# Flamingo block on one core: GpSimd's additions behind its clamps, the start of the pairs reordered, and the mean of x1 by two products of 16-bit parts

## The edit

GpSimd's `add_second(0)` and `add_first(1)` are issued behind all clamps of W2 tiles in place of ahead of the last ones. In chunk 1's FFN, weight parts 3 to 7 are made a tile or more earlier; ScalarE makes all but the first of chunk 2's high parts behind its last silu; VectorE takes the last hidden tile ahead of the low parts. TensorE's first product of each chunk waits for one block of low parts (the second for two), and at the start of the pairs the wait for the last `hidden` stands behind two products. From chunk 3 on (fronts of the pairs, six times) the mean is made of two products, of an fp16 and a bf16 part of the channel sum, that VectorE makes in the free half of `psum2`; they stand behind parts 3 and 4 of pair 4, where the fp32 product stood ahead of them. Chunk 2's own mean stays in fp32.

```diff
--- before.py
+++ after.py
@@ -62,7 +62,7 @@
                 num=8, inv=8, over=9, resid=9, mean=(11, 1), centre=10, square=11,
                 sum_var=11, var=(13, 0), rsqrt=13, norm=14, next_tok=12)
 
-SUMS_AT = {5: (0, 1), 8: (2,), 10: (3, 4), 11: (5,), 13: (6,), 14: (7,)}
+SUMS_AT = {5: (0, 1), 8: (2,), 9: (3,), 10: (4,), 11: (5,), 12: (6,), 13: (7,)}
 LATE_SUMS = {0: (8,), 1: (9,), 2: (10,), 3: (11,), 4: (12, 13), 5: (14, 15)}
 
 BETWEEN = {0: (), 1: (), 2: (10,), 3: (11,), 4: (13,), 5: (15,)}
@@ -98,6 +98,9 @@
         bv = sb("bv", [P, NB * KT, ROW], F32)
         decays = sb("decays", [P, KT, ROW], F32)
         psum2 = sb("psum2", [P, 2, TOK], F32)
+
+        sum_hi = psum2[:, 1, :].bitcast(F16)[:, 0:TOK]
+        sum_lo = psum2[:, 1, :].bitcast(BF16)[:, TOK:]
         wide = sb("wide", [P, 3, TOK], F32)
         var_eps, rstd, newton_tmp = (wide[:, i, :] for i in range(3))
         xn = sb("xn", [P, 2, KT * TOK], F32)
@@ -122,6 +125,7 @@
         gates = mats[:, 3 * P + 2 * KT:]
         minus = sb("minus", [P, P], F16)
         ones = sb("ones", [P, P], F32)
+        ones_16 = sb("ones_16", [P, P], F16)
         parts6 = sb("parts6", [P, NB * JB, 6], F32)
         moments = sb("moments", [P, NB * JB, 2], F32)
         tiny = sb("tiny", [P, 4, NB * JB], F32)
@@ -202,6 +206,7 @@
         y0_done, over_done, y_done, x1_done = sem("y0_done"), sem("over_done"), sem("y_done"), sem("x1_done")
         pair_sum, chan_sum = sem("pair_sum"), sem("chan_sum")
         stat_mean, stat_var = sem("stat_mean"), sem("stat_var")
+        part_hi, part_lo = sem("part_hi"), sem("part_lo")
         centred, squared, newton, normed = sem("centred"), sem("squared"), sem("newton"), sem("normed")
         xn_hi, xn_lo = sem("xn_hi"), sem("xn_lo")
         gate, lin, down = sem("gate"), sem("lin"), sem("down")
@@ -602,6 +607,11 @@
                 pe.wait_ge(exp_a, run.nth(KT - 1, KT))
                 pe.matmul(pst[:, :], ones[:, :], psum2[:, 0, :], start=True, stop=True).then_inc(stat_mean, 1)
 
+            def mean_of_parts(run):
+                pe.wait_ge(part_lo, run.nth_rows(0, 1))
+                pe.matmul(pst[:, :], ones_16[:, :], sum_hi, start=True, stop=False)
+                pe.matmul(pst[:, :], ones_16[:, :], sum_lo, start=False, stop=True).then_inc(stat_mean, 1)
+
             def var_full(run):
                 pe.wait_ge(chan_sum, run.nth_full(1, 2))
                 pe.wait_ge(centred, run.nth_full(1, NB))
@@ -740,15 +750,18 @@
 
                 pe.wait_ge(ring_loaded[p % 2], (run.r * (PAIRS // 2) + (p // 2 + 1 - PAIRS)) * 16)
                 if p == 0:
-                    pe.wait_ge(blocks_lo, run.nth_full(1, 4))
+                    pe.wait_ge(blocks_lo, run.nth_full(0, 4))
                 if begun:
                     pe.wait_ge(gated, Run(1).tile(SLOTS - 1))
-                    pe.wait_ge(hidden, Run(1).tile(SLOTS - 1))
                 else:
                     pe.wait_ge(acted, g * 4)
                 part(run, p, 1, 0, chain[0], True, False)
+                if p == 0:
+                    pe.wait_ge(blocks_lo, run.nth_full(1, 4))
                 part(run, p, 5, 0, fifth[0], False, False).then_inc(product[5][0], 1)
-                if not begun:
+                if begun:
+                    pe.wait_ge(hidden, Run(1).tile(SLOTS - 1))
+                else:
                     pe.wait_ge(pair_hidden, g * 3)
                 part(run, p, 1, 1, chain[1], True, False)
                 part(run, p, 5, 1, fifth[1], False, False).then_inc(product[5][1], 1)
@@ -770,12 +783,12 @@
                 if not begun:
                     pe.wait_ge(pair_hi, g * 2)
                 high_downs(run, p, 0)
-                if front and p == 4:
-                    mean_full(front_of(run))
                 for w in range(2):
                     pe.wait_ge(joined, g * 6 + (3 + w))
                     part(run, p, 3, w, fifth[w], False, True)
                     part(run, p, 4, w, chain[w], False, True).then_inc(product[4][w], 1)
+                if front and p == 4:
+                    mean_of_parts(front_of(run))
                 if front and p == 5:
                     var_full(front_of(run))
                 if begun:
@@ -789,7 +802,7 @@
                     pair(run, p, front)
 
             a, b = Run(0), Run(1)
-            pe.wait_ge(ones_set, 1)
+            pe.wait_ge(ones_set, 2)
             pe.wait_ge(mats_loaded, 16)
             mix_slots(0)
             for m in range(2):
@@ -1013,9 +1026,9 @@
                     if at(j, "norm"):
                         blocks_ready(ahead)
                         plain_hi(ahead, 0)
-                        sums_hi(ahead, 0)
-                        sums_hi(ahead, 1)
-                        plain_hi(ahead, 1)
+                sums_hi(ahead, 0)
+                sums_hi(ahead, 1)
+                plain_hi(ahead, 1)
 
             def keep_first(run, p):
 
@@ -1325,6 +1338,12 @@
                                       batch_cols(xnh[0], b)[:, 2 * m:2 * m + 2, :],
                                       ALU.subtract).then_inc(xn_lo, 1)
 
+            def sum_parts_of(run):
+                dve.wait_ge(chan_sum, run.nth_full(0, 2))
+                dve.tensor_scalar(sum_hi, psum2[:, 0, :], F16_MAX, -F16_MAX, ALU.min, ALU.max).then_inc(part_hi, 1)
+                dve.wait_ge(part_hi, run.nth_rows(0, 1))
+                dve.tensor_tensor(sum_lo, psum2[:, 0, :], sum_hi, ALU.subtract).then_inc(part_lo, 1)
+
             def centre(run):
                 dve.wait_ge(stat_mean, run.nth_full(0, 1))
                 for b in range(NB):
@@ -1482,10 +1501,10 @@
                         over(ahead)
                         for b in range(NB):
                             over_last(ahead, b)
+                    hidden_tile(run, j)
                     if j == SLOTS - 1:
                         plain_lo(ahead, 0)
                         sums_lo(ahead, 0)
-                    hidden_tile(run, j)
                     hidden_lo(run, j)
                     if at(j, "resid"):
                         residual(ahead, 0)
@@ -1575,6 +1594,8 @@
                         with_token(ahead, v, bv, scan_a, num_done, range(2, 4))
                     if front and p == 3:
                         residual(ahead, 0)
+                    if front and p == 4:
+                        sum_parts_of(ahead)
                     if front and p == 6:
                         normalise(ahead)
                     if front and p == 7:
@@ -1763,6 +1784,7 @@
                                            ALU.subtract).then_inc(pair_lo, 1)
 
             pool.memset(ones[:, :], 1.0 / D).then_inc(ones_set, 1)
+            pool.memset(ones_16[:, :], 1.0 / D).then_inc(ones_set, 1)
             pool.memset(decays[:, :, 0:2], 0.0).then_inc(pads_set, 1)
             pool.wait_ge(mats_loaded, 16)
             pool.tensor_scalar(minus[:, :], ident, -1.0, None, ALU.mult).then_inc(minus_set, 1)
@@ -1781,14 +1803,14 @@
             pool.wait_ge(rows_mm, 2 * KT)
             for j in range(0, 2):
                 hidden_lo(Run(0), j)
-            add_second(0)
-            add_first(1)
             for i in range(11, 13):
                 tile_clamp(i)
             for j in range(2, 4):
                 hidden_lo(Run(0), j)
             for i in range(13, TILES):
                 tile_clamp(i)
+            add_second(0)
+            add_first(1)
             add_third(0)
             ffn()
             pairs(Run(2, 1, 0))
```

## The program it belongs to

```python
def reference(x, ctx_2048, g_xattn, g_ffn, time_decay, time_first, W1, W2, W3):
    # x, ctx: (16, 256, 512) fp32; W1, W3: (2048, 512); W2: (512, 2048)
    x = x + tanh(g_xattn) * wkv(time_decay, time_first, layernorm(x), ctx)
    h = layernorm(x)
    h = silu(einsum('bsd,hd->bsh', h, W1)) * einsum('bsd,hd->bsh', h, W3)
    h = fwht(h)                       # Walsh-Hadamard over 2048, / sqrt(2048)
    return x + tanh(g_ffn) * einsum('bsh,dh->bsd', h, W2)

def wkv(...):                         # per batch and channel, over t, w = -exp(time_decay), u = time_first
    q = max(pp, u + k); e1 = exp(pp - q); e2 = exp(u + k - q)
    y = (e1 * aa + e2 * v) / (e1 * bb + e2)
    q2 = max(pp + w, k); aa, bb, pp = exp(pp + w - q2) * aa + exp(k - q2) * v, ..., q2
```

## Where the time went without the edit

| | |
|---|---|
| time, median of 3 runs | 1048.92 us (1047.85 to 1051.85) |
| the profiled execution | 1049.68 us, span 1047.9 us |
| TensorE matmuls busy | 992.5 us, 95% |
| VectorE busy | 802.5 us, 77% |
| ScalarE busy | 439.9 us, 42% |
| GpSimd busy | 254.5 us, 24% |
| mean granted TensorE clock | 0.991 |
| chain that ended last | PE 67%, DVE 19%, issue 6%, ACT 3%, DMA 3% |

### One profiled run, no edit

The page is one execution under the profiler, slowest core; times in us unless marked ns, Lnnn a source line. Parts: engine busy times, 40 slices in busy tenths (PEclk is TensorE's granted clock), DMA queues, the critical chain, the costliest instruction groups (busy, mean ns, idle before and its releaser), DMA issues.

```text
span 1047.9 us, 17438 instructions
## 1 busy us (share of the span) xinstructions
PE 992.5 (95%) x6922; PEld 692.4 (66%) x6988; DVE 802.5 (77%) x1304; ACT 439.9 (42%) x736; POOL 254.5 (24%) x196
## 2 busy tenths in 40 slices
PE   5759999899999999999999999999999999999998
PEld 4546444466677777777777677777777677777775
DVE  7957798999998994999679994999679994754333
ACT  6845561356144433545244433545244433522221
POOL 1433221003322223123222224122232224111111
PEclk9989999999999999999999999999999999999999
DMA  9699998675865545454635545554645533444331
GB/s 352 225 339 328 311 277 262 157 298 214 295 223 182 201 171 200 169 203 157 218 149 182 201 161 202 168 205 156 225 152 182 200 111 133 162 185 156 119 144 41
DMA packets 47042, 210.03 MB, mean 200 GB/s; under 512 B 9328, under 2 KB 26864, under 8 KB 36336
## 3 DMA queue, kind: packets, MB, share of 16 engines
q1 hardware_dynamic: 38128, 192.13, 50.4%
q0 software_dynamic: 8832, 16.78, 7.2%
HBM read 183.70 MB, written 41.97 MB: 215 GB/s over the span
## 4 chain that ended last, share of the span: by engine, by line
PE 67%; DVE 19%; issue 6%; ACT 3%; DMA 3%; POOL 0%; DVEq 0%; ACTq 0%
PE pl L712 8%; PE pl L710 8%; PE pl L711 8%; PE po L722 7%; PE po L724 7%; PE pg L710 6%; PE pg L712 6%; PE pg L711 6%; PE po L733 4%; PE po L731 3%; DMA up_sums<-w_t 3%; DVE x L1438 2%; DVE work L1611 2%; DVE bv L1291 1%; DVE eb L1287 1%
## 5 line engine op out<-in xcount | busy, mean ns | idle before, releaser
L1762 POOL TENSOR_TENSOR work<-work 128x512 bf16<-128x512 f32 x112 | 163.7, 1462 | 638.6 <-DVE work L1611 638.6
L722 PE MATMUL po<-work,w 128*128 128x512 f16 x456 | 173.2, 380 | 2.1 <-DVE x L1438 1.2
L724 PE MATMUL po<-work,w 128*128 128x512 f16 x456 | 172.8, 379 | 0.0
L1056 ACT ACTIVATE work<-work 128x256 f32<-128x256 f32 x168 | 68.4, 415 | 210.3 <-DVE work L1518 210.2
L1518 DVE TENSOR_TENSOR work<-pl,wts 128x256 f32<-128x256 f32 x168 | 65.3, 416 | 80.9 <-PE pl L712 78.1
L710 PE MATMUL pg<-wts 128*128 128x256 f16 x448 | 122.5, 273 | 4.9 <-DVE work L1518 4.9
L710 PE MATMUL pl<-xn,wts 128*128 128x256 f16 x448 | 122.4, 273 | 0.0
L711 PE MATMUL pl<-wts 128*128 128x256 bf16 x448 | 122.4, 273 | 0.0
L712 PE MATMUL pl<-wts 128*128 128x256 f16 x448 | 122.4, 273 | 0.0
L711 PE MATMUL pl<-xn,wts 128*128 128x256 bf16 x448 | 122.4, 273 | 0.0
L712 PE MATMUL pl<-xn,wts 128*128 128x256 f16 x448 | 122.4, 273 | 0.0
(11 more groups left out here) (207 smaller groups left out, 2136.4 us busy)
## 6 DMA issues: line engine op xcount, KB each, us to landing
wts<-up_stage SPq DMA_DIRECT2D x56, 2048.0 KB, 8.0
up_stage<-wts SPq DMA_DIRECT2D x8, 1024.0 KB, 10.3
up_stage<-wts SPq DMA_DIRECT2D x16, 512.0 KB, 5.8
ev<-ctx_t SPq DMA_DIRECT2D x7, 1024.0 KB, 11.4
xin<-x_t SPq DMA_DIRECT2D x7, 1024.0 KB, 6.8
bv<-x_tok SPq DMA_DIRECT2D x7, 1024.0 KB, 9.4
out_t<-x SPq DMA_DIRECT2D x7, 1024.0 KB, 5.0
wts<-up_sums SPq DMA_DIRECT2D x11, 512.0 KB, 9.0
```

The source lines that it names most:

```text
L722: pe.matmul(po[:, d, :], w2h[:, j, d * P:d * P + P], hh[:, b, :], start=start, stop=False, skip_group_check=True)
L724: pe.matmul(po[:, d, :], w2l[:, j, d * P:d * P + P], hh[:, b, :], start=False, stop=False, skip_group_check=True)
L1056: act.activation(sg[:, slot, cols], src, ACT.Silu, scale=(1.0, -1.0)[slot]).then_inc(acted, 1)
L1762: pool.tensor_tensor(hl[:, b, :], hf[:, slot, :], hh[:, b, :], ALU.subtract).then_inc(pair_lo, 1)
```

## Expected

TensorE, 95% busy and nearly always at full clock, was taken to bound the kernel. Gains 9.5 + 3 + 2.5 - 1 = 14 us, less about 1 for new small waits, gave 1035.9; predicted 1036 us, range 1029 to 1044.

## Measured

Change in run time: -0.4%.

The changed kernel took 1045.41 us (median of 12 runs, 1043.41 to 1047.16) against 1048.99 us (1047.17 to 1052.5): ratio 0.996, interval 0.995 to 0.9971. It is 3.6 us faster, where 13 us were forecast.

What follows compares the result with a forecast made beforehand.

Steps and rivals of the forecast that it cites:

- 9.5 us wait: Before chunk 1's FFN, TensorE idles 9.47 us behind a GpSimd clamp; clamps ahead of additions free it, 9.5 of 10.8 kept.
- The sums come some us later, but are read late: With GpSimd's clamps ahead of its additions, the sums in DRAM come some us later but are read late; no size given.
- VectorE was idle there as well, so the stage moves forward whole: Before chunk 1's FFN: VectorE idle too, so the stage should move forward whole, keeping 9.5 of 10.8 us.
- The way to the other side: Full DMA engines repay the 9.5 us, VectorE holds the pairs' start, mean parts cost 3 us in chunk 2: 1049 us.
- The start of the pairs: TensorE's 3.44 us idleness, released by the last hidden tile, plus 2.5 us lost at clock 0.50: 3 of 5.9 us gained.
- The mean: Two 16-bit products at 0.22 us each replace the 0.85 us fp32 product on TensorE: 0.42 us saved six times, 2.5 us.
- The extra 1 us charged for chunk 2: In chunk 2's pairs, where VectorE is full, making the mean's parts may cost TensorE 1 us.
- the two deductions of 1 us each: Taken off the gains: 1 us for the mean's parts in chunk 2's pairs, about 1 us for new small waits.

## Afterwards

### Why the prediction was wrong: the freed time ran into two DMA chains

**The main cause.** The change freed TensorE of a 9.5 us wait, as forecast, and was 10.9 us ahead at one point (a transpose began at 96.23 us in place of 107.09). Of this 3.1 us were left in the time: with GpSimd's old order put back the kernel took 1048.49 us in place of 1045.41. The rest was given back a little later, from 112 us on, where VectorE makes the first weight parts out of sums that GpSimd's DMAs add up in DRAM. SyncE loads such sums when the last addition has landed, and this load went out 7 us later than before, while VectorE came to it 10.7 us sooner. SyncE's queue and VectorE, before, then after:

```profile
99.37 2.91 SPq L422 DMA_DIRECT2D wts<-up_sums  x2
...
122.55 0.69 DVE L1457 TENSOR_SCALAR wts<-wts 128x1024 f16<-128x1024 f32 x1
```

```profile
106.42 1.65 SPq L427 DMA_DIRECT2D wts<-up_sums  x2
...
118.82 0.69 DVE L1476 TENSOR_SCALAR wts<-wts 128x1024 f16<-128x1024 f32 x1 [7.02 <-DMA wts<-up_sums]
```

The load had landed at 109.7 us before, 12.8 us ahead of its use; now it landed at 118.8, and VectorE was ready for it at 111.8. So VectorE waited 7.0 us, TensorE idled 6.3 us behind it and then ran 5 us at clock 0.50 (half of that is lost, 2.5 us). When these parts were made of data that needed no addition, with the same bytes moved but the first three loads sent from 88.25 us on, VectorE's wait went, TensorE's shrank to the 1.89 us of the kernel before, and the kernel took 1039.15 us, 6.3 us less. That shows that the wait for these sums is the cause.

**"The sums come some us later, but are read late": the step that failed.** It was said without a row. The program would have told that the sums of group 0 are read first of all, in tile 5, and the rows of the kernel before that there were only 12.8 us between landing and use: a stage that moves forward by 10.9 us leaves 1.9 us for any delay. The additions did not move forward with it. `add_second` of group 0, issued at 62.06 and 72.14 us before, now stood behind the clamps and went out from 75.56 us on. `add_third`, the last of the chain, went out no sooner and hardly later, before, then after:

```profile
86.51 1.87 POOL L1734 DMA_DIRECT2D up_sums<-up_sums  x2
```

```profile
86.60 0.89 POOL L1755 DMA_DIRECT2D up_sums<-up_sums  x1 [6.46 <-DMA up_sums<-up_sums]
```

But it landed after 19.7 us in place of 9.8. The reorder is not shown to be the cause of that: with GpSimd's old order put back and the rest of the change kept, `add_third` went out at 86.78 us and landed after 20.9, and the load of the sums at 107.78, later still than the 106.42 of the changed kernel. VectorE didn't wait there because it came to the sums only at 124.51 us. So against that kernel, which differs by the reorder alone, it is the consumer that moved, by 12.7 us, and not the sums. Why the additions landed sooner in the one profile of the kernel before is open.

**"VectorE was idle there as well, so the stage moves forward whole": wrong for the same reason.** The stage had a fixed point from outside, the chain of DMAs. The way to the other side that the prediction told (full DMA engines make the next stage wait for its loads and repay the 9.5 us) was half right: VectorE did wait for a load. But the loads themselves were not held by full engines, since loads of the same size that depend on nothing came in time; they were held by the additions ahead of them. What fullness costs the additions is seen only in part. The Trainium skill, page "DMA: Bandwidth & Descriptors", section "Queues, rings and completion order", states that each DMA engine goes round between the queues that have work, packet by packet; by that a transfer should take longer beside a busy queue. The traces agree: with three 512 KB loads sent beside them from 88.25 us on, the two `add_third` of group 0 landed after 26.5 and 24.0 us, in place of 19.7 and 17.2.

**The start of the pairs, forecast to give 3 us: it gave nothing, and cost some.** The prediction read one releaser, VectorE's last hidden tile, off a wait that had two. The weight loader's row in the kernel before names the other, the pair's first weights:

```profile
PEld pg L710 <- DMA wts<-up_stage: 3.9, 1, 3.9
```

That load, issued at 188.47 us, landed at 205.9, 1.0 us ahead of the first product at 206.93. The loads of the first two pairs, 2 MB each, land 16.8 to 18.0 us after their issue (the median of the two) in the six kernels in which the first stands behind the store of factors; and these factors need VectorE's statistics of chunk 3. So, in this order of SyncE's queue, the start could come much sooner only if those statistics did. The change moved a weight part of 1.9 us ahead of them. The stretch from the variance product of chunk 2 to a product ahead of the first mean in the pairs (181.75 to 266.62 us before) took 84.9 us before and 85.2 in the changed kernel, so nothing was gained. With GpSimd's old order put back it took 86.0, and on that order with the statistics made first again 81.6, the 3 us that were forecast; this kernel took 1045.85 us against 1048.49, 2.6 us less. That one move in a list of tiles cost as much as the mean saved. Whether it gives as much on GpSimd's new order was not run.

**The mean, forecast at 2.5 us: right.** The product went from 0.85 to 0.43 us on TensorE, six times, and VectorE's two operations (0.42 and 0.69 us) cost TensorE nothing that shows: from the product ahead of the first mean to the end the kernel before took 781.3 us and the changed one 778.9. Back in fp32 the kernel took 1049.28 us, 3.9 us more; 2.5 of them lie in the pairs, where they belong, and 1.4 ahead of them, where the mean changes nothing; their cause is open. The extra 1 us charged for chunk 2 was not seen: TensorE was 3.2 us ahead of the kernel before just ahead of that mean and 3.6 behind it (302.31 against 305.94 us). The factor agrees with the Trainium skill, page "FP8 and Floating Point Precision", section "TensorE Precision Notes", by which true fp32 goes through the array four times: 0.85 us against 0.22 for one 16-bit product of 512 columns.

**The forecast's total, with both waits away.** With the first weight parts freed of the additions and the pair's weights loaded ahead of the factors, the kernel took 1036.41 us. So two waits, 6.3 us and 2.7 us, make up 9.0 of the 9.4 us that were missed. That this comes so close to the 1036 us predicted is partly luck, as the early load is no part of the change and the terms differ. Measured between like matmuls of the profiles of this kernel and the kernel before, GpSimd's reorder gave 10.8 us by the variance product of chunk 2 (forecast 9.5), the start of the pairs 1.5 (forecast 3) and the mean 2.4 (forecast 2.5), the two deductions of 1 us each did not come, and 1.3 us were lost ahead of the first up product (63.97 us against 62.65), for which no run shows a cause.

### What to carry to other kernels

Before you credit a removed stall in full, follow forward from it every chain that does not move with the engine you freed (DMAs that depend on one another, loads behind a statistic in one queue), and compare when each result is there with when it will now be wanted. Here the chain's last addition went out at 86.6 us as before, while its consumer came 10.7 us sooner; the 12.8 us that lay between landing and use could not bear that and a slower landing too. And where a wait names one releaser, look at the weight loader's and the DMA's rows for a second one that came almost as late: making only the first faster gives no more than the distance between the two, 1.0 us here.

### What was not expected of the hardware

Additions in DRAM by GpSimd's DMAs are slow here, and how slow differs widely. The same two of 512 KB landed after 24.6 and 27.2 us in the changed kernel, after 19.4 and 26.1 with GpSimd's old order put back, and after 10.7 and 14.0 in the kernel before, each issued between 73.9 and 77.8 us, with a DMA share of 1.06 to 1.11 from 74 to 92 us; what makes the difference is open. A group of sums needs a copy and three additions, one behind the other.

Idle time of TensorE cost more than its length. After 6.3 us of it the clock was 0.50 for the 5 us from 133 to 138, and after 2.83 us it was 0.51 for the 2.7 us from 204.3 to 207.0 (both in the changed kernel). After shorter waits it can go either way: a wait of 2.01 us near 96 us left the clock at 1.00 in the changed kernel, while the same place, with 1.92 us idle in the kernel with GpSimd's old order and 2.11 us in the one with the fp32 mean, was followed by these stretches:

```profile
107.30:112.00 4.70, 4.63 (x16) 2.06 (x17) 0.92 (x1) 4.35 (x6) 0.18 (x1) 0.64 1.39 368
```

```profile
97.00:102.00 5.00, 4.80 (x17) 2.08 (x18) 1.05 (x1) 4.48 (x6) 0.00 (x0) 0.66 1.12 280
```

At clock 0.50 the 512-column products began 0.43 us apart, at 1.00 0.22. The Trainium skill, page "TensorE: Matmul & The Clock Gate", section "Wait — 56ns, not 53.3ns?", gives 426.7 and 215.7 ns for the same, which agrees with 1.2 and 2.4 GHz.
